# One key buffer for two layers, a ring of 16 exponentials and rewritten instruction orders in a transformer kernel

## The edit

The second layer's keys go into the same buffer as the first layer's, `KT` without its layer axis. The zeros are set once, by four memsets in place of eight, and the drain of a second-layer key tile waits until the last score of the first layer's last tile is filled. The ring of exponentials has 16 groups of 512 columns in place of 8. The five engines' order strings are rewritten; they hold the same letters, each as often as before.

```diff
--- before.py
+++ after.py
@@ -63,7 +63,7 @@
 EPS = 1e-5
 MASKED = -1e30
 VW = 32
-RING = 8
+RING = 16
 BANK = 512
 SCORE_BANKS, WORK_BANKS = 3, 4
 
@@ -245,20 +245,20 @@
 
 ORDER = {
     "tensor": spelled("tensor",
-        "cddcwdgdghhhhghihhhchjdjihjhdjhcjgjikhjhjgjjhdgjhkjhjhijjjhhkkhjjhjjhjjhoojijhhkkhjjhjjhjgjjhdjhkhjjhjihjhkkhj"
-        "jgjhjoojhjjhjkhhjjjihjhrkkjjhjjhjhjjshjrjojkkjjojhsjijjuvkkjjrujjJjjvjjJkkjjjsjjjjjCCkkDodouvJdgrGDsvuCJGDhhhh"
-        "CgdhihDhGdgGhjjhjhjijhhjjhjkhjjhjhjkgjjihhjjkkhjjhjjhjjhjjhjokjhjjoijkjjjkjjjkjrjjjkjjjsjjjkjjjkkuoovJrsvuJ"),
+        "cdcdddgwhghhhhhihghcjhjjijhdhcdgjhjjhkijdgjhjjhhkjhjhjjihgjhkhjjhkhjjhjjhjihjhoohdjjhhjjkjhjgjjhkhjjihjhkkjhjj"
+        "hjjhkjhojojhjjgjirkhjjhkkjjjhshjjjrjhjkkhjjhojhoujjjijsvJjjjkkjjrujjvjjsjCjjJjDjjjjkkkkCodoDuGvJdrgsCvuGJDghhh"
+        "ChdhhGDihdhGjjgjihhjhjjhkhjjhjkhjghjhjijhjhjjkkjjjhhjjjhjjhjjhjjkkkjjiojjojjjkjjjjkjjjkjjjrjjjkksoouvJrsvuJ"),
     "vector": spelled("vector",
-        "abcIaIbIIddecfedafedhhfhehbahhhhcfhbdhhedhcefhhflhdhehhlhhhhhhlofphhhhhlhdhhhehqhfhlhohhhhhhrphhqhslhtrohpsqtl"
-        "JABJArBsClDCtEdoeFpfJqArdBDsEteFJCAfhBhhhDCEhdhFeDhEfFdhehhhhfhhhhlhhhhhhlhhopqlrstlnopqrJstJ"),
+        "abIaIbcIIdcdefedfdahabhhehhfhhbhechfhdhecdhefhlfdhhhhhhlhhhhhhhhelhofdhhhephqhlhhhhhhfohlprhhqlhshhrhhthopqsJt"
+        "AlBrCJsDABlCtEFdoepqfDJAEBrdesFtCfJABhDhhEChFhhdDhEeFfhdehhhhfhhhhhlhhhhhlhhoplqrlsntopqrJstJ"),
     "scalar": spelled("scalar",
-        "bcIIIIbcffggfIgiwbfcijjbjIfjcgifjjjgjnjjgjjjifjjjIjjjjjnjIijjjjjjgjnjIjjjjijjfjgnjjjjqjjnjjjijjrjjjjIjqjjIjnjs"
-        "jjrjjiIsjujjqjjjjjujjjBnrjjjBjjjjjCCsnDFduIfqdgrGDBsufFCGDBCgFdiDfGFdgGjjjjijjfjjjjjjgijjjjIjjjjjjnjjnjjjijjjj"
-        "jqjjjjjjjrjjjjnjjsjjjnuqrsu"),
+        "bIIcbIIcffgwgfibgcjfijIbjjcgjfjfijIjgIjjjjjjnijgjjjjjjnijjfjIjnjjjjjgjjfijjIjjjjjjjnqjjjgijrjjjqnjjjjjjjjrjnIs"
+        "jIjujjisjjjjjqjjjurjBIjjjCjjsjjDjnjjBCnFdDufqGdrBgFsCfuGDgBCFdGDiFfdGgijjjjjfjjjjIIgjjijjjjjnjjjjjjjjjjjjjinjj"
+        "jjjjjjjjjjjqjjjjjjnrnsuqrsu"),
     "gpsimd": spelled("gpsimd",
-        "aaddddaIaddedIInennpdnIIqpnqnIepeIqAAInDndpAdqDIADdDdInnpnqpq"),
+        "aaddadaeddIdIndIndpneIneIqpnqnIpAqIeIDAnndpqDAdADdDdInInpqnpq"),
     "sync": spelled("sync",
-        "HHiiHiiHHiiHiHHiHJJHiJiiiJJJ"),
+        "iHHiHiHiiHiiHHiHJJJiHiHiiJJJ"),
 }
 
 UNITS = [unit for step in ORDER["tensor"] for unit in units_of(step)]
@@ -342,7 +342,7 @@
         ropedk = sb("ropedk", [P, KV])
         k2slot = sb("k2slot", [P, GROUPS, SLOT], F32R)
         QT = sb("QT", [P, QRING, PAIRS, BANK], F32R)
-        KT = sb("KT", [P, LAYERS, GROUPS, SEQ], F32R)
+        KT = sb("KT", [P, GROUPS, SEQ], F32R)
         V = sb("V", [P, LAYERS, NT, GROUPS, VW])
         rowmax = sb("rowmax", [P, 2, MAXIMA])
         minus_max = sb("minus_max", [NJ, 2, P])
@@ -377,7 +377,7 @@
         own_copied = [sem(f"own_copied{m}") for m in range(MT)]
         slots_set, neghalf_set, values_set = sem("slots_set"), sem("neghalf_set"), sem("values_set")
         seen_set = sem("seen_set")
-        keys_cleared = [sem(f"keys_cleared{layer}") for layer in range(LAYERS)]
+        keys_cleared = sem("keys_cleared")
         lora_filled, lora_ready = sem("lora_filled"), sem("lora_ready")
 
         work_filled = [sem(f"work_filled{k}") for k in range(WORK_BANKS)]
@@ -538,9 +538,9 @@
 
         @block.gpsimd
         def _(pool):
-            def clear_keys(layer, t):
-
-                nc.gpsimd.memset(KT[:, layer, :, t * P:(t + 1) * P].bitcast(F32), 0.0).then_inc(keys_cleared[layer], 1)
+            def clear_keys(t):
+
+                nc.gpsimd.memset(KT[:, :, t * P:(t + 1) * P].bitcast(F32), 0.0).then_inc(keys_cleared, 1)
 
             def set_slots():
                 nc.gpsimd.memset(kslot[:].bitcast(F32), 0.0).then_inc(slots_set, 1)
@@ -598,7 +598,7 @@
                                                   tab[:, e, :].unsqueeze(1).to_broadcast([P, GROUPS, HALF]), ALU.mult)
                 ins.then_inc(sink_ready, 1)
 
-            clear_keys(0, 0)
+            clear_keys(0)
             nc.gpsimd.memset(neghalf[:], -0.5).then_inc(neghalf_set, 1)
 
             pool.wait_ge(neghalf_set, 1)
@@ -624,7 +624,7 @@
                         nc.gpsimd.memset(seen_own_sb[:, 0:BANK - SHARE * QB], 0.0).then_inc(seen_set, 1)
                         set_slots()
                     else:
-                        clear_keys(0, t)
+                        clear_keys(t)
                 elif kind == "QKV":
                     if at == [0, 0]:
                         pool.wait_ge(tables_loaded, 16 * 2)
@@ -644,7 +644,6 @@
 
                         nc.gpsimd.memset(V[:, 1], 1.0).then_inc(values_set, 1)
                     inverse_deviation(2, *at)
-                    clear_keys(1, *at)
                 elif kind == "KV":
                     if at[0] == 0:
                         pool.wait_ge(layer2_loaded, 16 * 5)
@@ -735,10 +734,10 @@
                     ropedk[:].rearrange("p (h d) -> p h d", d=HD).unsqueeze(2).to_broadcast([P, GROUPS, 2, HD]),
                     ACT.Copy).then_inc(hik_ready, 1)
 
-            def drain_keys(unit, layer, first, pairs, t):
+            def drain_keys(unit, first, pairs, t):
 
                 src = bank(unit)[:, 0:pairs * P].rearrange("r (p k) -> r p k", p=pairs)
-                dst = KT[:, layer, first:first + 2 * pairs, t * P:(t + 1) * P].rearrange("r (p g) k -> r p g k", g=2)
+                dst = KT[:, first:first + 2 * pairs, t * P:(t + 1) * P].rearrange("r (p g) k -> r p g k", g=2)
 
                 wait_filled(act, work_filled, unit)
                 nc.scalar.activation(dst[0:SLOT, :, 0, :], src[0:SLOT], ACT.Copy)
@@ -753,7 +752,7 @@
                     drain(unit, QT[:, n % QRING, q, :].rearrange("r (j h q) -> r h j q", j=JPT, h=QPG),
                           bank(unit).rearrange("r (h j q) -> r h j q", j=JPT, h=QPG), SCORE_SCALES[layer_of(n)])
                 if not own_tile(n):
-                    drain_keys(("KT", n, hf), 0, GH * hf, 2, n)
+                    drain_keys(("KT", n, hf), GH * hf, 2, n)
 
             def exps(n, hf, i, c):
                 s = GH * BLOCKS.index((n, hf, i)) + c
@@ -802,7 +801,7 @@
                 elif kind == "QT":
                     if at[1] == 0 and not own_tile(at[0]):
 
-                        act.wait_ge(keys_cleared[0], at[0] + 1)
+                        act.wait_ge(keys_cleared, at[0] + 1)
                     drain_qkt(*at)
                 elif kind == "MT":
                     n, hf = at
@@ -842,8 +841,8 @@
                     split_hi_keys(*at)
                 elif kind == "KT2":
 
-                    act.wait_ge(keys_cleared[1], at[0] + 1)
-                    drain_keys(step, 1, 0, PAIRS, at[0])
+                    act.wait_ge(scores_filled, GH * (BLOCKS.index((NT - 1, 1, key_tiles(NT - 1) - 1)) + 1))
+                    drain_keys(step, 0, PAIRS, at[0])
 
         @block.tensor
         def _(pe):
@@ -957,7 +956,7 @@
 
             def natural(n, hf, j, pair):
 
-                keys, diagonal, layer = keys_of(n, j), key_step(n), layer_of(n)
+                keys, diagonal = keys_of(n, j), key_step(n)
                 minus = neg_own_sb if own_tile(n) else neg_sb
                 last_keys = [("KT2", t) for t in range(key_tiles(n))][-SHARE:] if own_tile(n) else [("KT", n, hf)]
                 units = natural_units(n, hf, j, pair)
@@ -966,7 +965,7 @@
                     q = gs[0] // 2
                     open_unit(unit, [("QT", n, q)] + last_keys)
                     ins = nc.tensor.matmul(bank(unit)[:, 0:len(gs) * keys], QT[:, n % QRING, q, j * P:(j + 1) * P],
-                                     KT[:, layer, gs[0]:gs[-1] + 1, 0:keys], start=True, stop=len(gs) == 1)
+                                     KT[:, gs[0]:gs[-1] + 1, 0:keys], start=True, stop=len(gs) == 1)
                     if len(gs) == 1:
                         close_unit(ins, unit)
                 for unit in units:
@@ -986,7 +985,7 @@
             def score(n, hf, i, c):
 
                 s = GH * BLOCKS.index((n, hf, i)) + c
-                g, layer = GH * hf + c, layer_of(n)
+                g = GH * hf + c
                 if i == 0 and c == 0:
 
                     pe.wait_ge(shift_ready[half_index(n, hf)], 16 * 2)
@@ -995,7 +994,7 @@
                     pe.wait_ge(exp_done, s - SCORE_BANKS + 1)
                 lo, hi = columns_of(n, i)
                 masked = partial_blocks(n, i)
-                ins = nc.tensor.matmul(scores[:, s % SCORE_BANKS, lo:hi], KT[:, layer, g, i * P:(i + 1) * P],
+                ins = nc.tensor.matmul(scores[:, s % SCORE_BANKS, lo:hi], KT[:, g, i * P:(i + 1) * P],
                                        QT[:, n % QRING, g // 2, lo:hi], start=True, stop=not masked)
                 mask = later_own_sb if own_tile(n) else later_sb
                 if masked:
@@ -1023,9 +1022,9 @@
                 for _ in range(count):
```

(6 more changed lines are left out.)

## The program it belongs to

```
x: [4, 512, 512]                                   # batch, sequence, hidden, fp32
x = x + attn_a(layernorm(x))                       # 32 query heads, 8 key heads of 16, RoPE, causal softmax, biases
x = x + ffn(layernorm(x))                          # 512x512 linear + mixture of 8 rank-16 experts
x = x + attn_b(layernorm(x))                       # the same shapes, other RoPE base and scale, no biases
x = x + ffn(layernorm(x))
# attention: q, k, v = x @ W.T; q, k = rope(q), rope(k)
# probs = softmax(mask(q @ k.T * scale)); out = (probs @ v) @ Wo.T
```

## The kernel as it stood

| | us |
|---|---|
| time, median of 3 runs (lowest to highest) | 225.42 (224.88 to 226.46) |
| time of the profiled execution | 226.66 |
| its span on the slowest core (core 6) | 224.5 |
| spans of the eight cores | 221.3 to 224.5 |
| TensorE matmuls busy | 211.9 (94%) |
| VectorE busy | 163.8 (73%) |
| ScalarE busy | 140.5 (63%) |
| GpSimd busy | 86.7 (39%) |
| TensorE's share of the chain of waits | 74% |

### One profiled run, no edit

One profiled execution on the slowest core, in us unless ns is written; L12 is line 12 of the kernel. 1 busy time (PEld: TensorE's weight loads), 2 busy tenths in 40 slices (PEclk: granted clock), 3 DMA queues, 4 the chain that ended last, 5 costly groups with the idle time before them and its releaser, 6 DMA issues.

```text
span 224.5 us, 4057 instructions; the slowest of 8 cores (221.3 to 224.5 us)
## 1 busy us (share of the span) xinstructions
PE 211.9 (94%) x1331; PEld 150.1 (67%) x1331; DVE 163.8 (73%) x486; ACT 140.5 (63%) x299; POOL 86.7 (39%) x135
## 2 busy tenths in 40 slices
PE   6879999999999999999999999989999999999873
PEld 5657968768465856648586658986786665555861
DVE  1466787888999999899676626767869999542652
ACT  2542584889882976759657782656578686695120
POOL 3833293332581130924647543494230042003030
PEclk9996999999999999999999999999999999999998
DMA  5999500300040000120023120000000000000011
GB/s 113 207 270 154 184 1 1 99 7 0 9 140 25 1 3 1 43 81 19 3 73 93 50 93 0 1 3 0 3 25 3 0 4 0 26 3 0 0 47 47
DMA packets 7539, 10.30 MB, mean 46 GB/s; under 512 B 2176, under 2 KB 4304, under 8 KB 7520
## 3 DMA queue, kind: packets, MB, share of 16 engines
q1 hardware_dynamic: 7520, 10.06, 16.3%
HBM read 8.91 MB, written 0.52 MB: 42 GB/s over the span
## 4 chain that ended last, share of the span: by engine, by line
PE 74%; DVE 8%; ACT 4%; DMA 4%; issue 4%; POOL 3%; SPq 2%; ACTq 0%; DVEq 0%; POOLq 0%
PE scores L998 14%; PE ctx_ps L1017 12%; PE work L968 11%; PE work L914 8%; PE work L920 7%; PE work L916 7%; PE work L896 5%; PE scores L1003 5%; DMA probs<-in_w 4%; DVE rowmax L1231 2%; POOL rstd L557 1%; PE scores L1024 1%; POOL x_sb L566 1%; PE work L1098 1%; ACT KT L745 1%
## 5 line engine op out<-in xcount | busy, mean ns | idle before, releaser
L769 ACT ACTIVATE probs<-scores 128x512 f32<-128x512 f32 (+1 forms) x128 | 66.5, 570 | 20.8 <-PE scores L998 12.0
L998 PE MATMUL scores<-QT,KT 128*128 128x512 f32 (+1 forms) x128 | 48.4, 430 | 0.0
L968 PE MATMUL work<-KT,QT 128*128 128x384 f32 (+11 forms) x144 | 43.0, 381 | 0.6 <-ACT KT L745 0.4
L1227 DVE CUSTOM_DVE_ANT_0 work<-work,seen_sb 128x288 f32<-128x288 f32 (+7 forms) x64 | 34.6, 604 | 0.3 <-PE work L968 0.3
L968 PEld LDWEIGHTS work<-KT,QT 128*128 128x128 f32 x144 | 25.4, 190 | 12.4 <-issue 5.0
L998 PEld LDWEIGHTS scores<-QT,KT 128*128 128x128 f32 x128 | 23.4, 190 | 11.8 <-ACT probs L769 5.5
L1017 PE MATMUL ctx_ps<-probs,V 128*32 128x512 f32 (+1 forms) x256 | 30.3, 574 | 0.0
L580 POOL TENSOR_TENSOR rot<-qk,sin_sb 128x160 f32<-128x160 f32 (+1 forms) x24 | 14.3, 613 | 33.1 <-DVE qk L1170 23.6
L1231 DVE TENSOR_REDUCE rowmax<-work 128x2 f32<-128x128 f32 (+7 forms) x48 | 19.9, 463 | 5.0 <-PE work L977 4.8
L914 PE MATMUL work<-w_hi,xT_hi 128*128 128x384 f32 (+1 forms) x64 | 20.6, 338 | 2.6 <-DVE w_lo L1362 2.4
L557 POOL TENSOR_TENSOR rstd<-veps,neghalf 128x1 f32<-128x1 f32 x14 | 8.6, 611 | 33.9 <-DVE veps L1146 27.1
(11 more groups left out here) (132 smaller groups left out, 445.1 us busy)
## 6 DMA issues: line engine op xcount, KB each, us to landing
stage<-in_w SPq DMA_DIRECT2D x6, 384.0 KB, 3.1
stage<-in_wd SPq DMA_DIRECT2D x4, 512.0 KB, 5.5
stage<-in_wf SPq DMA_DIRECT2D x2, 536.0 KB, 3.9
x_sb<-in_x SPq DMA_DIRECT2D x4, 256.0 KB, 5.4
probs<-in_w SPq DMA_DIRECT2D x2, 384.0 KB, 8.6
x_own<-x_sb SPq DMA_DIRECT2D x4, 128.0 KB, 2.6
b_sb<-in_b SPq DMA_DIRECT2D x2, 192.0 KB, 8.6
QT<-minus_max SPq DMA_DIRECT2D x24, 4.0 KB
```

Source lines behind the costliest of these rows:

```text
L769: nc.scalar.activation(probs[:, s % RING, lo:hi], scores[:, s % SCORE_BANKS, lo:hi], ACT.Exp).then_inc(exp_done, 1)
L968: ins = nc.tensor.matmul(bank(unit)[:, 0:len(gs) * keys], QT[:, n % QRING, q, j * P:(j + 1) * P], KT[:, layer, gs[0]:gs[-1] + 1, 0:keys], ...
L998: ins = nc.tensor.matmul(scores[:, s % SCORE_BANKS, lo:hi], KT[:, layer, g, i * P:(i + 1) * P], QT[:, n % QRING, g // 2, lo:hi], start=Tru ...
L1227: drained(nc.vector.tensor_tensor_reduce(bank(unit)[:, 0:keys], bank(unit)[:, 0:keys], seen[:, BANK - keys:BANK], 1.0, MASKED, ALU.add, AL ...
```

## On the chip

The kernel now needs 0.86% less time.

| | before | changed |
|---|---|---|
| time, median of 11 runs | 225.63 us | 223.7 us (222.86 to 225.41) |
| ratio, with its 95% interval | | 0.9914 (0.9889 to 0.9939) |
| profiled execution / its slowest core's span | 226.66 / 224.5 us | 223.53 / 221.4 us |
| median core's span in that execution | 222.2 us | 220.6 us |

The change makes the kernel 0.9% faster, 1.9 us. The forecast was 223.3 us. Medians here are of all runs; every ratio leaves out the executions in a slower state, in which cores of one die have a lower granted clock.

What follows compares the result with a forecast made beforehand. TensorE's own stream was taken to bound the kernel, so the change could only win back holes: 225.4 less 1.1 (border) and 1.0 us (exponentials) gives about 223.3 us, range 220.0 to 227.0.

Steps and rivals of the forecast that it cites:

- The border: Between the layers: four memsets gone and the stretch put in another order, 0.9 to 1.3 us back.
- The exponentials: TensorE's weight loads idle 5.5 us ahead of scores, 3.3 ahead of products with V; deeper ring gives 1 us back.
- The new wait for the last first-layer score: Costs nothing: in TensorE's new order all those scores stand ahead of the first key transpose.
- The start and the end: Start (until about 20 us) waits for weights from memory, end is a serial chain; neither has less work, nothing counted.
- The way to the other side: New orders put VectorE's row maxima later, holding TensorE up some 3 us, at 228.5 us; slower by over 1%: 0.19.

## Afterwards

### Why the prediction was right, and which of its terms were not

The forecast was 223.3 us, 2.1 less than before: 1.1 from the border between the layers and 1.0 from the exponentials. The kernel took 223.7 us against 225.6, ratio 0.9914 (0.9889 to 0.9939). The main cause is the border: with the second layer's keys cleared once and only the border's stretch of the orders replaced, on the old ring of 8 and with all other orders as before, the kernel took 225.27 us against 226.74, ratio 0.9922 (0.9886 to 0.9957), as large a gain as that of the whole change.

- **The border, forecast at 0.9 to 1.3 us back.** The mechanism was right, the size too small: between the same two points of TensorE's work (the last first-layer dense product, and the third product of the second layer's keys and values) the changed kernel took 1.6 us less. The forecast counted TensorE's idle time alone. Of that 1.0 us came back (1.31 to 0.28), and the same matmuls, whose ends are modelled, were busy for 0.55 us less; why, is open. The forecast put the memset of 0.95 us first. Taken away alone, it shortened the stretch by 0.65 us, and the time showed no gain (ratio 1.0011, 0.998 to 1.0043). The remaining 0.9 us come from the order. In the traces, GpSimd's bias add and key sine came ahead of the queries' sine, its 3.07 us of weight splitting left the border, VectorE's sum beside it fell from 0.95 to 0.42 us, and TensorE did transposes of 0.60 us that were ready ahead of the one of u, for which it had waited 0.88 us. Which of these weighs most was not taken apart.
- **The exponentials, forecast at 1 us back by the deeper ring.** This step failed. TensorE's weight loads waited longer for exponentials, 8.0 us ahead of scores (5.5 before) and 4.8 ahead of the products with V (3.3 before). The wait that the ring itself makes is another, that of ScalarE for a free place, and it was 1.9 us in all before and none in the changed kernel. What those 1.9 us cost was not measured, as a deeper ring under the old orders was not run; the border's gain needs no deep ring. What the ring does is carry the other new orders, in which TensorE runs up to 16 groups of scores ahead of the products with V, where the old ones had at most 10: with the ring set back to 8 and five products moved forward the kernel took 235.73 us, 4.2% more than before.
- **The new wait for the last first-layer score, forecast at nothing.** It held: in the changed kernel the last of these scores ended at about 131 us, and the first drain that waits for it began at 143.3 us.
- **The start and the end, forecast at nothing.** For the start it held: 0.1 us longer. For the end it did not quite. From ahead of the feed-forward of the fifth tile to the last product, the changed kernel and the one with the tail's order alone took 22.6 us, the kernel before and the one with the border's order alone 23.2, on every core with complete records. With the tail's order alone the old kernel's time was unchanged (0.9997, 0.9969 to 1.0026), an interval that leaves room for 0.6 us.
- **The way to the other side, row maxima that come later and hold TensorE up by some 3 us.** No row gave the 3 us, and with 225.4 they make 228.4 and not 228.5. A loss came, by another way. The first layer took 1.4 us longer up to its last tile's scores, but between 34 and 108 us TensorE and its weight loads waited 0.3 us for row maxima, against 2.6 before; what grew there are the waits for exponentials, from 2.2 to 6.1 us. That these make the 1.4 us was not shown. With that layer's old order put back the kernel took 223.71 us, no less than the changed one, since the seam behind it cost 0.8 us.

That the total came so near is in part luck. The border gave 0.5 us more than its term, the exponentials' term did not come, and the stretches outside the border nearly cancel: +1.4 us in the first layer, -0.3 up to the border, -1.0 in the second layer behind it.

### What to carry to other kernels

Where several in-order engines meet in a serial stretch, read what else stands in each queue there: work that nobody waits for, as the splitting of later weights, is best kept out of it; work that is ready, as the transposes behind the wait for u, is best put ahead of the wait; and a removed instruction may pay less than its length (0.65 us for 0.95 here). Count a hole's worth at equal work and not by idle time alone. Compare two orders at points where both have done the same work, over the whole of a stretch, core by core, and not at its best step, and try a piece of an order only with cuts at which every engine has the same steps behind it. Whether a buffer may be made shallower again depends on how long its producer is held, which begins well before the point where the kernel would stop.

### What the runs showed of the hardware that was not expected

- VectorE's addition of two SBUF operands of 128x256 took 0.42 us in the changed kernel and 0.95 us beside GpSimd's subtractions in the kernel before. In the kernel that only clears the keys once, a 128x128 addition at 150.19 us took 0.28 us beside the same subtractions, so not every one is hit.
- TensorE's time between two points of equal work repeats from core to core within 0.08 us behind the first layer's last tile's scores, where no transfer is waited for, and so far closer than whole times do: the border took 13.65 to 13.67 us in the changed kernel and in the one with the border's order alone. What breaks this is one wait for the transfer of the row maxima in the second layer: none of the eight cores had it in the profiled execution of before, two in the changed kernel (0.6 us) and four with the tail's order alone (0.8 to 1.1 us).
- TensorE's granted clock fell at the start on some cores: in the profiled execution of before it was 0.75 from 18 to 24 us on core 6, whose span was 224.5 us, and 1.00 on six others, whose spans were 221.3 to 222.4 us. In the 6 us ahead of it that core's TensorE had been busy for 4.45 us. In the profiled execution of the changed kernel no core fell before 24 us, though one had been busy for 4.45 of the same 6 us too. The slowest core sets the time, so such a fall on one core costs a run about 2 us. Core 6 of before, TensorE's busy time, granted clock, DMA share and GB/s by stretch:

```profile
12.00:18.00 6.00, 4.45 (x22) 0.96 0.89 245
18.00:24.00 6.00, 6.00 (x26) 0.75 0.96 196
24.00:30.00 6.00, 5.84 (x48) 1.00 0.25 93
```

0.75 of the full clock in the mean of this stretch means that the engine ran at the lower of its two levels (1.2 GHz) for about half of it.
